# Spreading the ternary layout transfers over a whole cross attention, and giving GpSimd a quarter of a scan's C products

## The chip, the core and the metric

One core of a Trainium2 chip runs the whole kernel as one program. The metric is the time of one execution on the device in microseconds (us). Before the change it is 1816.34 us, the median of 3 runs (1815.04 to 1817.34).

The engines: TensorE (PE; its weight loads are PEld) multiplies matrices, VectorE (DVE) and ScalarE (ACT) work elementwise, GpSimd (POOL) too, and SyncE (SP) issues all transfers of this kernel on one queue.

## The reference, cut to what matters

The model has two layers over 256 tokens (8 batches of 32) of width 512. Each layer is a cross attention to a context of 8 x 512 tokens, a token mixer and a feed-forward stage. In the second layer the mixer is a selective scan, and the feed-forward stage has octonion weights rounded to three values:

```python
def step(state, xs):                       # the scan, D = 1024 channels, N = 16 states
    d_t, B_t, C_t, u_t = xs
    dA = jnp.exp(d_t[..., None] * A)
    state = dA * state + (d_t * u_t)[..., None] * B_t[:, None, :]
    y_t = jnp.einsum('bdn,bn->bd', state, C_t)
    return (state, y_t)
...
def ternary_dequant(W):                    # gate, up and down weights of the last stage
    scale = jnp.mean(jnp.abs(W))
    Wq = scale * jnp.clip(jnp.round(W / scale), -1.0, 1.0)
    ...
x = x + _L1_xattn_ref(_layernorm(x), ctx_4096, ...)
x = x + _L1_attn_ref(_layernorm(x), ...)
x = x + _L1_ffn_ref(_layernorm(x), ...)
```

## The kernel before, in words

The kernel is a row of stages, and each stage gives every engine its own list of instructions. Order between engines is kept by semaphores alone: an engine stops at a wait_ge until another has counted up far enough, and everything behind the wait in its list stands too. Float32 products are made of a high and a low half (split_matmul, L67 to L69): ScalarE copies the high half, and another engine subtracts it to get the low one.

**Ternary weights.** In the self-attention stage of layer 0 the rounded weights are stored to tern_scratch in DRAM. The last stage needs them as blocks laid out by octonion row and column. Ternary.spread (L1908) copies them from DRAM to DRAM, in 3 x 64 = 192 transfers of 42.5 KB, and takes a part number and the number of parts. Its transfers are read by load_in (L1922), in the scan stage (o_m_gate, o_m_up), and by load_down, in the last stage.

**Second cross attention** (stage_context, tag x1_c in the code, x_c in the views). The context comes in 64 chunks of 128 tokens, 4 for each of 8 batches (CHUNKS = 4). For a chunk, TensorE projects keys (kp, two groups) and values (vp, two groups) and transposes the keys (turn_keys, L810, to ktp). With each chunk of batch b it also does two heads of the attention of batch b - 1, so batch 0 has no attention beside it. SyncE loads chunk n (load_chunk, L548 to L551) when the low half of chunk n - 2 is made (ct_lo_done). ScalarE makes the high half of chunk n + 1 (make_hi, L597) in front of the squares of chunk n's keys (L602), and the scaled keys (khat, L674) come from these. The engines' lists are written out for the first pair of batches and put in a hardware loop over the other three pairs (over_batches). SyncE calls spread in the first pair only, after the loads of the third and fourth chunk of each batch, with 4 parts in all, so 48 transfers at each place. Other work of SyncE here is the store of a batch's attention (store, L566) and the loads of queries and latents (L556 to L560).

**Scan stage** (stage_scan). The 1024 channels are MC = 8 blocks k of 128, the 16 states PIECES = 4 pieces q of PN = 4. A piece is a tile of 128 x 1024 (4 states x 256 tokens); its number is at = 4 k + q.
- ScalarE makes dA(k, q) with 4 exps (L1686) into one of two PSUM buffers, when the scan of two pieces before is done. After the 4 pieces of a block it makes the high half w_hi(k) of the output weights (L1689, it waits for w_in), and then that of y of the block before (make_hi, L1674).
- GpSimd makes x(k, q) = du x B (L1716) into one of XR = 4 buffers, then w_lo(k) (L1719), then the low half of y of two blocks before (make_lo, L1704).
- VectorE scans (L1799) from dA and x into the one PSUM buffer h and multiplies by C (L1806) into one of HR = 3 buffers hc. finish(k - 1) (L1781, L1786), which adds D x u and multiplies by the gate, comes after the second piece of block k.
- TensorE adds the 4 states of a piece with a unit matrix (sums, L1628), and at the end multiplies y by the output weights (product), two blocks of it before the last sums.
- SyncE loads B and C, then o_m_gate and o_m_up (L1924, 2.7 MB each), then the output weights w_raw(k), 256 KB each in two buffers (L1604); from the third on it waits for w_lo(k - 2).

Of the kernel before, what the change touches and what calls it, by code (L numbers as in the profile page):

```python
# [458 lines left out]
def stage_context(c, tag, chunks, ocur, stored, proj, ctxT_dram, mask_dram, eps, w_hi, w_lo, q_dram, klat_dram, vlat_dram, o_dram,  # L459
# [9 lines left out]
    with ExitStack() as st:  # L469
# [72 lines left out]
        @block.sync  # L542
        def _(sp):
            if with_mask:
                for g in range(GRP):
                    sp.dma_start(mask[g * Q:(g + 1) * Q, :], mask_dram).then_inc(m_in, 16)

            def load_chunk(pair, par, t):  # L548
                n = chunk_no(pair, par, t)
                wait(sp, ct_lo_done, n - 1)  # L550
                sp.dma_start(ct_raw[:, t % 2], ctxT_dram[n]).then_inc(ct_in[t % 2], 16)  # L551

            def load_queries(pair, par):
                b = pair * 2 + par
                wait(sp, s_ready, (b - 1) * KVH)
                sp.dma_start(qcur[:, par], q_dram[b]).then_inc(q_in[par], 16)  # L556
                if with_latents:
                    wait(sp, o_ready, (b - 1) * KVH)
                    sp.dma_start(klat[:, par], klat_dram[b]).then_inc(q_in[par], 16)
                    sp.dma_start(vlat[:, par], vlat_dram[b]).then_inc(q_in[par], 16)  # L560

            def store(pair, par):

                b = pair * 2 + par
                sp.wait_ge(o_done, (b - 1) * KVH)
                sp.dma_start(o_dram[b - 2], ocur[:, par]).then_inc(o_out[par], 16)  # L566

            def run(pair, par):
                fill = spread if isinstance(pair, int) and pair == 0 else None
                if attends(pair, par):  # L570
                    load_chunk(pair, par, 0)
                    load_chunk(pair, par, 1)
                else:

                    for i in range(2):
                        sp.wait_ge(stored[i], 16 * Q_STORES // 2)
                if not (isinstance(pair, int) and pair == 0):
                    store(pair, par)
                load_queries(pair, par)
                for t in range(2, CHUNKS):  # L580
                    load_chunk(pair, par, t)
                    if fill:
                        fill(sp, par * 2 + t - 2, 4)

            over_batches(sp, run)
            for g in range(proj.ahead):
                proj.load(sp, g)
            store(B // 2, 0)
            store(B // 2, 1)
# [940 lines left out]
def stage_scan(c, wx, wdt, lnw, dt_bias, A, Dp, bc_dram, u, sg, wout_dram, ternary, m_gate, m_up, m_in):  # L1530
# [11 lines left out]
    with ExitStack() as st:  # L1542
# [12 lines left out]
        x = sb("sc_x", [P, XR, PN, TOK])  # L1555
        hc = sb("sc_hc", [P, HR, PN, TOK])
        ax = hc[:].rearrange("p r n t -> p (r n) t")[:, 0:MC, :]
        yT_hi, yT_lo = sb("m_yT_hi", [P, MC, TOK], F32R), sb("m_yT_lo", [P, MC, TOK], F32R)
# [17 lines left out]
        c_in = [sem(f"mp_c_in{q}") for q in range(PIECES)]  # L1576
        dA_done, reset, x_done, x0_done, h_done, hc_done, hc_used, y1_done, y2_done, hi_done, lo_done = (
            sem(f"sc_{n}") for n in ("dA_done", "reset", "x_done", "x0_done", "h_done", "hc_done", "hc_used",
                                     "y1_done", "y2_done", "hi_done", "lo_done"))
        w_in = [sem(f"sc_w_in{i}") for i in range(2)]  # L1580
# [26 lines left out]
        def _(pe):  # L1607
# [17 lines left out]
            def sums(k, q):  # L1625
                pe.wait_ge(hc_done, PIECES * k + q + 1)
                for n in range(PN):
# [27 lines left out]
        def _(act):  # L1655
# [21 lines left out]
            for k in range(MC):  # L1677
                act.wait_ge(d_done, k // 2 + 1)
                src = delta[:, k, :].rearrange("p (b t) -> p b t", t=Q)[:, :, 1:]
                for q in range(PIECES):  # L1680
# [6 lines left out]
                    last.then_inc(dA_done, 1)  # L1687
                act.wait_ge(w_in[k % 2], 16 * (k // 2 + 1))
                act.activation(w_hi[:, k, :], w_raw[:, k % 2], ACT.Copy).then_inc(w_hi_done, 1)  # L1689
                if k:  # L1690
                    make_hi(k - 1)
            make_hi(MC - 1)

        @block.gpsimd
        def _(pool):
# [6 lines left out]
            def make_lo(k):  # L1702
                pool.wait_ge(hi_done, k + 1)
                pool.tensor_tensor(yT_lo[:, k, :], y2[:, k % 2], yT_hi[:, k, :].bitcast(F32),  # L1704
                                   ALU.subtract).then_inc(lo_done, 1)

            pool.wait_ge(x0_done, EARLY)
            pool.wait_ge(du_done, MC // 2)
            for k in range(MC):
                for q in range(0 if k else EARLY, PIECES):  # L1710
# [3 lines left out]
                    if at >= XR:  # L1714
                        pool.wait_ge(h_done, at - XR + 1)
                    pool.tensor_tensor(x[:, at % XR], du[:, k, :].unsqueeze(1).to_broadcast([P, PN, TOK]),  # L1716
                                       b_all[:, piece(q), :], ALU.mult).then_inc(x_done, 1)
                pool.wait_ge(w_hi_done, k + 1)
                pool.tensor_tensor(w_lo[:, k, :], w_raw[:, k % 2], w_hi[:, k, :].bitcast(F32),  # L1719
                                   ALU.subtract).then_inc(w_lo_done, 1)  # L1720
                if k >= 2:
                    make_lo(k - 2)
            make_lo(MC - 2)
# [3 lines left out]
        def _(dve):  # L1727
# [61 lines left out]
            for k in range(MC):  # L1789
                for q in range(PIECES):  # L1790
# [3 lines left out]
                    else:  # L1794
                        dve.wait_ge(x_done, at - EARLY + 1)
                    dve.wait_ge(dA_done, at + 1)
                    if at:
                        dve.wait_ge(hc_done, at)
                    dve.tensor_tensor_scan(h[:], dA[at % 2][:], x[:, at % XR].rearrange("p n t -> p (n t)"), 0.0,  # L1799
# [3 lines left out]
                    if at >= HR:  # L1803
# [3 lines left out]
                                      c_all[:, piece(q), :], ALU.mult).then_inc(hc_done, 1)  # L1807
                    if k and q == 1:
                        finish(k - 1)
# [403 lines left out]
```

## Time and profile before

| | |
|---|---|
| median of 3 runs | 1816.34 us (1815.04 to 1817.34) |
| profiled execution | 1812.34 us, span 1810.6 us |
| PE busy | 1584.3 us (87%), x8286 |
| PEld busy | 1309.5 us (72%) |
| DVE busy | 945.7 us (52%), x1619 |
| ACT busy | 731.2 us (40%) |
| POOL busy | 628.8 us (35%) |
| transfers, queue q1 | 140.43 MB, 24.2% of 16 DMA engines |
| mean granted TensorE clock | 0.954 |
| second cross attention, chunks | about 892 to 1475 us of the span |
| scan stage | about 1597 to 1766 us |

The profiled execution is one execution; its time is 1.7 us over its span. Busy shares are means over stages with different limits, so a stage is read from its own stretch of the timeline. In a row of the timeline, the first number is the start and the second the busy time, in us; the bracket at its end is idle time of the engine just before it and what ended it. SPq rows are issues of transfers by SyncE.

### The profile page before, as it was taken

How to read it: one execution, taken by the hardware profiler on the slowest of the kernel's cores; microseconds unless marked ns; L12 is line 12 of the kernel's file. 1: busy time of each engine (PE TensorE's matmuls, PEld its weight loads, DVE VectorE, ACT ScalarE, POOL GpSimd, SP SyncE). 2: the span in 40 equal slices, each digit the busy share in tenths (PEclk: the TensorE clock that was granted, in tenths of full speed). 3: DMA queues.
4: the chain of work that ended last, by engine and by line, in shares of the span. 5: the costliest groups of instructions: out<-in, count | busy, mean ns of one | idle time of the engine just before them, and what ended most of it. 6: DMA issues, size and time to landing. Idle time of an engine off the chain costs nothing. (4 is left out here: it accounts for less than half of the span.)

```text
span 1810.6 us, 23700 instructions
## 1 busy us (share of the span) xinstructions
PE 1584.3 (87%) x8286; PEld 1309.5 (72%) x8286; DVE 945.7 (52%) x1619; ACT 731.2 (40%) x1419; POOL 628.8 (35%) x605
## 2 busy tenths in 40 slices
PE   6799999999999688788976999999999998855577
PEld 5578888888888566666755888888888876743457
DVE  5525555555555665547213444444444455668972
ACT  5434444444444353445313333343433344444422
POOL 4524434444344200116213333333333430126741
PEclk9999999999999998889998999999999999868998
DMA  7410101110120361546334211011010206442002
GB/s 272 147 34 18 42 9 45 41 41 12 41 87 0 97 215 72 186 163 208 112 74 92 66 53 41 12 46 35 23 46 6 87 12 206 143 164 83 18 0 74
DMA packets 99933, 141.41 MB, mean 78 GB/s; under 512 B 20513, under 2 KB 64705, under 8 KB 95761
## 3 DMA queue, kind: packets, MB, share of 16 engines
q1 hardware_dynamic: 99856, 140.43, 24.2%
q8 instruction: 44, 0.72, 0.2%
q14 instruction: 33, 0.26, 0.0%
HBM read 118.88 MB, written 29.88 MB: 82 GB/s over the span
## 5 line engine op out<-in xcount | busy, mean ns | idle before, releaser
L67 PE MATMUL x_c_kp<-x_w_hi,x_ct_hi 128*128 128x512 f32 x512 | 210.4, 411 | 11.9 <-POOL x_ct_lo L754 8.5
L67 PE MATMUL x_c_vp<-x_w_hi,x_ct_hi 128*128 128x512 f32 x512 | 212.9, 416 | 1.5 <-ACT x_c_vv L611 1.5
L760 POOL TENSOR_TENSOR x_c_krr<-x_c_kms,minus_half 128x4 f32<-128x4 f32 x128 | 128.9, 1007 | 226.3 <-DVE x_c_kms L669 226.0
L69 PE MATMUL x_c_kp<-x_w_hi,x_ct_lo 128*128 128x512 f32 x512 | 201.7, 394 | 0.0
L69 PE MATMUL x_c_vp<-x_w_hi,x_ct_lo 128*128 128x512 f32 x512 | 201.2, 393 | 0.0
L68 PE MATMUL x_c_vp<-x_w_lo,x_ct_hi 128*128 128x512 f32 x512 | 201.1, 393 | 0.0
L68 PE MATMUL x_c_kp<-x_w_lo,x_ct_hi 128*128 128x512 f32 x512 | 200.9, 392 | 0.0
L754 POOL TENSOR_TENSOR x_ct_lo<-x_ct_raw,x_ct_hi 128x512 fp32r<-128x512 f32 x62 | 79.4, 1281 | 339.2 <-ACT x_ct_hi L597 339.2
L611 ACT ACTIVATE x_c_vv<-x_c_vp 128x512 f32<-128x512 f32 x128 | 76.5, 598 | 297.5 <-PE x_c_vp L69 297.5
L602 ACT ACTIVATE x_c_ksq<-x_c_kp 128x512 f32<-128x512 f32 x128 | 76.6, 598 | 207.7 <-PE x_c_kp L69 206.1
L765 POOL TENSOR_TENSOR x_c_k_lo<-x_c_kT,x_c_k_hi 128x512 fp32r<-128x512 f32 x114 | 146.8, 1287 | 0.0
L840 PE MATMUL x_c_op<-x_c_pT,x_c_vv 128*128 128x128 f32 x1024 | 137.3, 277 | 1.0 <-DVE x_ocur L705 1.0
L840 PEld LDWEIGHTS x_c_op<-x_c_pT,x_c_vv 128*128 128x128 f32 x1024 | 130.5, 191 | 8.1 <-DVE x_c_pT L701 0.6
L666 DVE TENSOR_REDUCE x_c_kss<-x_c_ksq 128x4 f32<-128x512 f32 x128 | 86.3, 674 | 95.5 <-ACT x_c_ksq L602 95.1
L674 DVE TENSOR_TENSOR x_c_khat<-x_c_kp,x_c_krr 128x512 f32<-128x512 f32 x128 | 87.9, 687 | 88.8 <-POOL x_c_krr L760 88.8
L1628 PE MATMUL sc_yp<-sc_hc,ident 128*128 128x256 f32 x256 | 73.8, 438 | 63.3 <-DVE sc_hc L1806 63.2
L67 PEld LDWEIGHTS x_c_kp<-x_w_hi,x_ct_hi 128*128 128x128 f32 x512 | 96.9, 189 | 35.1 <-issue 14.1
L67 PEld LDWEIGHTS x_c_vp<-x_w_hi,x_ct_hi 128*128 128x128 f32 x512 | 97.0, 189 | 23.1 <-ACT x_c_vv L611 2.9
L1628 PEld LDWEIGHTS sc_yp<-sc_hc,ident 128*128 128x128 f32 x256 | 52.3, 215 | 84.7 <-DVE sc_hc L1806 65.2
L69 PEld LDWEIGHTS x_c_vp<-x_w_hi,x_ct_lo 128*128 128x128 f32 x512 | 96.7, 189 | 21.9
L69 PEld LDWEIGHTS x_c_kp<-x_w_hi,x_ct_lo 128*128 128x128 f32 x512 | 96.6, 189 | 21.9
L68 PEld LDWEIGHTS x_c_kp<-x_w_lo,x_ct_hi 128*128 128x128 f32 x512 | 97.2, 190 | 18.2
(303 smaller groups left out, 3564.5 us busy)
## 6 DMA issues: line engine op xcount, KB each, us to landing
x_ct_raw<-ctxT SPq DMA_DIRECT2D x64, 256.0 KB, 3.3
x_o_raw<-wo SPq DMA_DIRECT2D x64, 256.0 KB, 5.9
x_q_raw<-wq SPq DMA_DIRECT2D x14, 1024.0 KB, 6.5
x_q_raw<-wkv SPq DMA_DIRECT2D x8, 1024.0 KB, 5.5
q_scratch<-x_ocur SPq DMA_DIRECT2D x32, 256.0 KB, 2.3
x_c_qcur<-q_scratch SPq DMA_DIRECT2D x16, 512.0 KB, 4.1
o_scratch<-x_ocur SPq DMA_DIRECT2D x16, 512.0 KB, 3.0
x_o_oraw<-o_scratch SPq DMA_DIRECT2D x32, 256.0 KB, 3.6
```

The costliest lines, as they stand in the source:

```text
L67: pe.matmul(out, a_hi, b_hi, start=first, stop=False)
L68: pe.matmul(out, a_hi, b_lo, start=False, stop=False)
L69: return pe.matmul(out, a_lo, b_hi, start=False, stop=last)
L602: act.activation(ksq[:], kp[j][:], ACT.Square).then_inc(ksq_done, 1)
L611: act.activation(vv[:, par, t, j * COLS:(j + 1) * COLS], vp[:], ACT.Copy).then_inc(v_done, 1)
L666: dve.tensor_reduce(kss[:, j, :], ksq[:].rearrange("p (g n) -> p g n", g=GRP), AX.X, ALU.add).then_inc(kss_done, 1)
L674: dve.tensor_tensor(khat[:, j, :].rearrange("p (g n) -> p g n", g=GRP), kp[j][:].rearrange("p (g n) -> p g n", g=GRP), krr[:, j, :].unsque ...
L754: pool.tensor_tensor(ct_lo[:, slot], ct_raw[:, slot], ct_hi[:, slot].bitcast(F32), ALU.subtract).then_inc(ct_lo_done, 1)
L760: pool.tensor_tensor(krr[:, j, :], kms[:, j, :], c.minus_half[:, 0:GRP], ALU.pow).then_inc(krr_done, 1)
L765: pool.tensor_tensor(k_lo[:], kT[:, par, j, :], k_hi[:].bitcast(F32), ALU.subtract).then_inc(head_lo_done, 1)
L840: last = pe.matmul(op[:, 0:P], vv[:, par, k, j * HD:(j + 1) * HD], pT[:, slot, k * P:(k + 1) * P], start=k == 0, stop=k == CHUNKS - 1 and ...
L1628: last = pe.matmul(yp[k % 2][:], c.ident[:], hc[:, (PIECES * k + q) % HR, n, :], start=q == n == 0, stop=q == PIECES - 1 and n == PN - 1)
```

## The change

- spread is called in every load_chunk from the third chunk on, as part n - 2 of 62. SyncE's list in this stage is therefore written out for all 8 batches; the first cross attention has no spread and keeps the loop.
- In the scan, the fourth piece (q = 3, LAST) of blocks 0 to 6 is scanned into a new SBUF buffer hs, and GpSimd multiplies it by C (states), after the four x of the next block. A new semaphore hp_done counts these products. TensorE's sums of such a piece and VectorE's next scan into hs wait for it.
- GpSimd's w_lo(k - 1) and make_lo(k - 3) come behind states(k - 1) in block k. ScalarE makes w_hi(k), with its wait for w_in, after the first piece of block k, and make_hi(k - 2) after the second. VectorE's finish(k - 1) moves behind the third product of block k.

```diff
--- before.py
+++ after.py
@@ -549,6 +549,8 @@
                 n = chunk_no(pair, par, t)
                 wait(sp, ct_lo_done, n - 1)
                 sp.dma_start(ct_raw[:, t % 2], ctxT_dram[n]).then_inc(ct_in[t % 2], 16)
+                if spread and n >= 2:
+                    spread(sp, n - 2, B * CHUNKS - 2)
 
             def load_queries(pair, par):
                 b = pair * 2 + par
@@ -566,7 +568,6 @@
                 sp.dma_start(o_dram[b - 2], ocur[:, par]).then_inc(o_out[par], 16)
 
             def run(pair, par):
-                fill = spread if isinstance(pair, int) and pair == 0 else None
                 if attends(pair, par):
                     load_chunk(pair, par, 0)
                     load_chunk(pair, par, 1)
@@ -579,10 +580,12 @@
                 load_queries(pair, par)
                 for t in range(2, CHUNKS):
                     load_chunk(pair, par, t)
-                    if fill:
-                        fill(sp, par * 2 + t - 2, 4)
-
-            over_batches(sp, run)
+
+            if spread:
+                for b in range(B):
+                    run(b // 2, b % 2)
+            else:
+                over_batches(sp, run)
             for g in range(proj.ahead):
                 proj.load(sp, g)
             store(B // 2, 0)
@@ -1554,6 +1557,7 @@
         bcT = sb("mp_bcT", [2 * MN, TOK])
         x = sb("sc_x", [P, XR, PN, TOK])
         hc = sb("sc_hc", [P, HR, PN, TOK])
+        hs = sb("sc_hs", [P, PN, TOK])
         ax = hc[:].rearrange("p r n t -> p (r n) t")[:, 0:MC, :]
         yT_hi, yT_lo = sb("m_yT_hi", [P, MC, TOK], F32R), sb("m_yT_lo", [P, MC, TOK], F32R)
         w_raw = sb("sc_w_raw", [P, 2, D])
@@ -1574,9 +1578,10 @@
                  "ax_done", "e_done", "l_done", "d_done", "du_done"))
         b_in = [sem(f"mp_b_in{q}") for q in range(PIECES)]
         c_in = [sem(f"mp_c_in{q}") for q in range(PIECES)]
-        dA_done, reset, x_done, x0_done, h_done, hc_done, hc_used, y1_done, y2_done, hi_done, lo_done = (
+        dA_done, reset, x_done, x0_done, h_done, hc_done, hc_used, y1_done, y2_done, hi_done, lo_done, hp_done = (
             sem(f"sc_{n}") for n in ("dA_done", "reset", "x_done", "x0_done", "h_done", "hc_done", "hc_used",
-                                     "y1_done", "y2_done", "hi_done", "lo_done"))
+                                     "y1_done", "y2_done", "hi_done", "lo_done", "hp_done"))
+        LAST = PIECES - 1
         w_in = [sem(f"sc_w_in{i}") for i in range(2)]
         w_hi_done, w_lo_done, out_ready, summed = (sem(f"sc_{n}") for n in ("w_hi_done", "w_lo_done", "out_ready",
                                                                              "summed"))
@@ -1623,7 +1628,10 @@
                     last.then_inc(dl_ready, 1)
 
             def sums(k, q):
-                pe.wait_ge(hc_done, PIECES * k + q + 1)
+                if q == LAST and k < MC - 1:
+                    pe.wait_ge(hp_done, k + 1)
+                else:
+                    pe.wait_ge(hc_done, LAST * k + q + 1)
                 for n in range(PN):
                     last = pe.matmul(yp[k % 2][:], c.ident[:], hc[:, (PIECES * k + q) % HR, n, :],
                                      start=q == n == 0, stop=q == PIECES - 1 and n == PN - 1)
@@ -1685,10 +1693,12 @@
                         dst = dA[at % 2][:, n * TOK:(n + 1) * TOK].rearrange("p (b t) -> p b t", t=Q)[:, :, 1:]
                         last = act.activation(dst, src, ACT.Exp, scale=A[:, k, q * PN + n:q * PN + n + 1])
                     last.then_inc(dA_done, 1)
-                act.wait_ge(w_in[k % 2], 16 * (k // 2 + 1))
-                act.activation(w_hi[:, k, :], w_raw[:, k % 2], ACT.Copy).then_inc(w_hi_done, 1)
-                if k:
-                    make_hi(k - 1)
+                    if q == 0:
+                        act.wait_ge(w_in[k % 2], 16 * (k // 2 + 1))
+                        act.activation(w_hi[:, k, :], w_raw[:, k % 2], ACT.Copy).then_inc(w_hi_done, 1)
+                    if k >= 2 and q == 1:
+                        make_hi(k - 2)
+            make_hi(MC - 2)
             make_hi(MC - 1)
 
         @block.gpsimd
@@ -1703,6 +1713,20 @@
                 pool.wait_ge(hi_done, k + 1)
                 pool.tensor_tensor(yT_lo[:, k, :], y2[:, k % 2], yT_hi[:, k, :].bitcast(F32),
                                    ALU.subtract).then_inc(lo_done, 1)
+
+            def states(k):
+                at = PIECES * k + LAST
+                pool.wait_ge(h_done, at + 1)
+                if k == 0:
+                    pool.wait_ge(c_in[LAST], 16)
+                if at >= HR:
+                    pool.wait_ge(hc_used, at - HR + 1)
+                pool.tensor_tensor(hc[:, at % HR], hs[:], c_all[:, piece(LAST), :], ALU.mult).then_inc(hp_done, 1)
+
+            def weight_lo(k):
+                pool.wait_ge(w_hi_done, k + 1)
+                pool.tensor_tensor(w_lo[:, k, :], w_raw[:, k % 2], w_hi[:, k, :].bitcast(F32),
+                                   ALU.subtract).then_inc(w_lo_done, 1)
 
             pool.wait_ge(x0_done, EARLY)
             pool.wait_ge(du_done, MC // 2)
@@ -1715,11 +1739,13 @@
                         pool.wait_ge(h_done, at - XR + 1)
                     pool.tensor_tensor(x[:, at % XR], du[:, k, :].unsqueeze(1).to_broadcast([P, PN, TOK]),
                                        b_all[:, piece(q), :], ALU.mult).then_inc(x_done, 1)
-                pool.wait_ge(w_hi_done, k + 1)
-                pool.tensor_tensor(w_lo[:, k, :], w_raw[:, k % 2], w_hi[:, k, :].bitcast(F32),
-                                   ALU.subtract).then_inc(w_lo_done, 1)
-                if k >= 2:
-                    make_lo(k - 2)
+                if k:
+                    states(k - 1)
+                    weight_lo(k - 1)
+                if k >= 3:
+                    make_lo(k - 3)
+            weight_lo(MC - 1)
+            make_lo(MC - 3)
             make_lo(MC - 2)
             make_lo(MC - 1)
 
@@ -1794,8 +1820,15 @@
                     else:
                         dve.wait_ge(x_done, at - EARLY + 1)
                     dve.wait_ge(dA_done, at + 1)
+                    if q == LAST and k < MC - 1:
+                        if k:
+                            dve.wait_ge(hp_done, k)
+                        dve.tensor_tensor_scan(hs[:].rearrange("p n t -> p (n t)"), dA[at % 2][:],
+                                               x[:, at % XR].rearrange("p n t -> p (n t)"), 0.0, ALU.mult,
+                                               ALU.add).then_inc(h_done, 1)
+                        continue
                     if at:
-                        dve.wait_ge(hc_done, at)
+                        dve.wait_ge(hc_done, LAST * k + q)
                     dve.tensor_tensor_scan(h[:], dA[at % 2][:], x[:, at % XR].rearrange("p n t -> p (n t)"), 0.0,
                                            ALU.mult, ALU.add).then_inc(h_done, 1)
                     if k == 0:
@@ -1805,7 +1838,7 @@
                     dve.wait_ge(h_done, at + 1)
                     dve.tensor_tensor(hc[:, at % HR], h[:].rearrange("p (n t) -> p n t", n=PN),
                                       c_all[:, piece(q), :], ALU.mult).then_inc(hc_done, 1)
-                    if k and q == 1:
+                    if k and q == 2:
                         finish(k - 1)
             finish(MC - 1)
             dve.wait_ge(out_ready, 1)
```

`spread` itself is not changed:

```python
def spread(self, sp, part, parts):
    if part == 0:
        sp.wait_ge(self.stored, 16 * 6)
    for at in range(part * 3 * OC * OC // parts, (part + 1) * 3 * OC * OC // parts):
        ...
```

## Rows read from the trace of the kernel before

**Rows 1.** SyncE's timeline, first chunks of the second cross attention.
```profile
895.66 30.68 SPq L1915 DMA_DIRECT2D oct_in_scratch<-tern_scratch  x48
926.38 0.58 SPq L551 DMA_DIRECT2D x_ct_raw<-ctxT  x1
927.00 30.54 SPq L1915 DMA_DIRECT2D oct_in_scratch<-tern_scratch  x48
957.59 1.06 SPq L551 DMA_DIRECT2D x_ct_raw<-ctxT  x2
```

**Rows 2.** TensorE's timeline, key transposes of chunks 0 to 3, two per chunk.
```profile
900.04 0.60 PE L810 MATMUL x_c_ktp<-ident,x_c_khat 128*128 128x128 f32 x4
903.75 0.60 PE L810 MATMUL x_c_ktp<-ident,x_c_khat 128*128 128x128 f32 x4
912.38 0.60 PE L810 MATMUL x_c_ktp<-ident,x_c_khat 128*128 128x128 f32 x4
...
933.26 1.12 PE L810 MATMUL x_c_ktp<-ident,x_c_khat 128*128 128x128 f32 x4 [8.40 <-DVE x_c_khat L674]
938.27 0.60 PE L810 MATMUL x_c_ktp<-ident,x_c_khat 128*128 128x128 f32 x4
964.75 1.12 PE L810 MATMUL x_c_ktp<-ident,x_c_khat 128*128 128x128 f32 x4 [17.71 <-DVE x_c_khat L674]
969.41 0.60 PE L810 MATMUL x_c_ktp<-ident,x_c_khat 128*128 128x128 f32 x4
```

**Rows 3.** Stretch with the second gap: us, busy time by engine, PEclk, DMA share, GB/s.
```profile
950.00:975.00 25.00, 10.25 (x44) 8.55 (x45) 5.01 (x10) 8.58 (x16) 6.29 (x6) 0.66 0.51 117
```

**Rows 4.** A later batch's third chunk, its load and its use, and landings of L551.
```profile
1120.62 14.83 SPq L551 DMA_DIRECT2D x_ct_raw<-ctxT  x3
...
1132.96 0.62 ACT L597 ACTIVATE x_ct_hi<-x_ct_raw 128x512 fp32r<-128x512 f32 x1
...
DMA to landing us min/median/max: 2.5/3.1/5.1
```

**Rows 5.** Groups by line, 1640 to 1748 us: xcount | busy us, mean ns | idle before.
```profile
L1716 POOL TENSOR_TENSOR sc_x<-m_du,m_b 128x1024 f32<-128x1024 f32 x28 | 64.9, 2349 | 0.0
L1799 DVE TENSOR_TENSOR_SCAN sc_h<-sc_dA,sc_x 128x1024 f32<-128x1024 f32 x27 | 62.0, 2295 | 6.9 <-POOL sc_x L1716 4.4
...
L1719 POOL TENSOR_TENSOR sc_w_lo<-sc_w_raw,sc_w_hi 128x512 fp32r<-128x512 f32 x7 | 8.9, 1266 | 29.5 <-ACT sc_w_hi L1689 29.5
L1704 POOL TENSOR_TENSOR m_yT_lo<-sc_y,m_yT_hi 128x256 fp32r<-128x256 f32 x7 | 5.0, 723 | 0.0
```

**Rows 6.** VectorE's timeline in the scan, blocks 0 to 2.
```profile
1626.50 2.30 DVE L1799 TENSOR_TENSOR_SCAN sc_h<-sc_dA,sc_x 128x1024 f32<-128x1024 f32 x1
...
1630.26 2.30 DVE L1799 TENSOR_TENSOR_SCAN sc_h<-sc_dA,sc_x 128x1024 f32<-128x1024 f32 x1
...
1634.01 2.30 DVE L1799 TENSOR_TENSOR_SCAN sc_h<-sc_dA,sc_x 128x1024 f32<-128x1024 f32 x1
...
1642.02 2.30 DVE L1799 TENSOR_TENSOR_SCAN sc_h<-sc_dA,sc_x 128x1024 f32<-128x1024 f32 x1 [4.35 <-POOL sc_x L1716]
...
1661.80 2.30 DVE L1799 TENSOR_TENSOR_SCAN sc_h<-sc_dA,sc_x 128x1024 f32<-128x1024 f32 x1
1664.20 1.23 DVE L1806 TENSOR_TENSOR sc_hc<-sc_h,m_c 128x1024 f32<-128x1024 f32 x1
...
1666.20 2.29 DVE L1799 TENSOR_TENSOR_SCAN sc_h<-sc_dA,sc_x 128x1024 f32<-128x1024 f32 x1
```

**Rows 7.** ScalarE at the end of block 0, and the transfer ahead of w_raw.
```profile
1637.71 0.63 ACT L1689 ACTIVATE sc_w_hi<-sc_w_raw 128x512 fp32r<-128x512 f32 x1 [7.24 <-DMA sc_w_raw<-wout]
1638.25 3.19 ACT L1686 ACTIVATE sc_dA<-m_delta,m_A 128x248 f32<-128x248 f32 x8
...
o_m_up<-oct_in_scratch SPq DMA_DIRECT2D x1, 2720.0 KB, 21.8
```

**Rows 8.** VectorE's timeline, finish of the last block.
```profile
1756.33 0.49 DVE L1781 SCALAR_TENSOR_TENSOR sc_yp<-m_u,m_Dp,sc_yp 128x256 f32<-128x256 f32 x1 [4.45 <-PE sc_yp L1628]
```

## The prediction

> **What bounds the kernel now.** The order of reading was: the page (shares by engine, 40 slices), the chain of waits of SyncE, then the timeline of the two stretches that the diff touches. TensorE is busy for 87% of the span, so outside short stretches only its work and its idle time count. In the second cross attention the SyncE timeline shows the ternary transfers in blocks of 48 issues, and one block takes 30.68 us [rows 1]. A chunk without attention takes 12.34 us of TensorE (912.38 - 900.04) [rows 2], so a block is longer than two chunks. The load of chunk 3 stands behind the first block and is issued at 926.38, that of chunk 4 behind the second, at 957.59 [rows 1]. ScalarE waits for both loads before it squares the keys of the chunk before, and so TensorE stands still in front of the key transposes for 8.40 and for 17.71 us [rows 2]. The granted clock of the stretch with the second gap is 0.66 of full speed [rows 3].
>
> The scan is bound otherwise: VectorE does per piece a scan (2295 ns on average) and a C product of 1.22 us, with a distance of 3.76 us from scan to scan (1630.26 - 1626.50), and 4.40 us where finish() lies between (1666.20 - 1661.80) [rows 5, 6]. TensorE, ScalarE and GpSimd follow it. Its one long stop is at the second channel block: the scan there starts 8.01 us after the one before (1642.02 - 1634.01) [rows 6], because ScalarE waits 7.24 us for sc_w_raw [rows 7], and GpSimd's w_lo and x come after it.
>
> **Part 1, the spread transfers.** Now 3 or 4 issues (192 over 62 parts) follow each chunk load. By 30.68/48 = 0.64 us each this is 1.9 to 2.6 us of SyncE per chunk [rows 1]. The cover: at a batch's third chunk, where SyncE has least time (it waits for the store first), the load is issued at 1120.62 and ScalarE wants it at 1132.96 [rows 4], 12.3 us later; loads of this line landed after 5.1 us at most, also those issued between two blocks [rows 4]. The issues stand behind that load and ahead of the next one, which has a whole chunk of time. They stand ahead of the store too, but in SyncE's own wait for it. The same 192 transfers are merely later, and their readers are loads of the scan and of the stage behind it. The output weights' first loads come at most 4 issues later, and nobody reads them before the last chunk is done. So the loop written out costs nothing that I can find, and both gaps go.
> - Gaps: 8.40 + 17.71 = 26.11 us.
> - The clock after them: from first to second transpose of a chunk it takes 3.71 us undisturbed (903.75 - 900.04), 5.01 after the first gap and 4.66 after the second [rows 2]: 1.30 + 0.95 = 2.25 us.
> - Sum: **-28.4 us**. What is late next in these chunks is TensorE itself. The idle time at the head of each later pair of batches belongs to the other engines' loops and stays.
>
> **Part 2, the scan.** Removed from VectorE: 7 of 32 C products. Where scan follows scan, the distance falls from 3.76 to one scan. The trace has no such pair: it is between 2.2 (the overlap of neighbours that don't wait for each other) and 2.40 (scan to its own product, 1664.20 - 1661.80) [rows 6]; I take 2.30, nearest to the scan's own 2295 ns. The result goes to SBUF instead of PSUM; VectorE's other operations of this size show no difference that counts. Saved: 7 x (3.76 - 2.30) = **-10.2 us**, bounds -9.5 and -10.9.
>
> GpSimd's round grows by the product. The nearest rows are sc_x with the same shape, 2349 ns, and sc_w_lo with two full operands of half the size, 1266 ns, so 2.35 to 2.53 [rows 5]. Round: four sc_x at 2.35, 2.53, 1.27 and 0.72 = 13.9 us at most, against VectorE's new round 2 x 3.76 + 4.40 + 2.30 = 14.22. GpSimd just keeps up. With T as the end of scan (k-1, 3): x(k, 3) is done at T + 2.4, the product at T + 4.9; VectorE wants its buffer hs back at T + 11.9, TensorE's sums (k-1, 3) are done at T + 7 and finish(k-1), behind the third product, comes at T + 11. Behind TensorE's new wait stand the next block's sums, and VectorE waits for them only in the ring of hc at T + 9.8. So the new waits cost nothing; this is also why finish() is moved by one piece. make_hi and make_lo a round later stay within y2's two buffers. The load of w_raw(k) is issued after weight_lo(k-2), at T + 6 of that round, and wanted at T + 11.5.
>
> **The moved wait costs.** ScalarE waited for w_in after all four dA pieces of a block; now it waits after the first. For block 0 the transfer is behind 5.4 MB of o_m_gate and o_m_up in SyncE's queue, and w_hi(0) starts at 1637.71 [rows 7]. Behind that wait now stand dA(0, 1) to dA(0, 3). The exps follow at 1638.25, take half of 3.19 us for one piece [rows 7], and scan (0, 1) starts at 1639.9 instead of 1626.50 [rows 6]: **+13.4 us**. GpSimd's own wait for w_hi(0) moves behind x(1, 0), so the old stop goes: 8.01 - 3.76 = **-4.3 us**; 0.4 us of a late product two blocks later I count too. Landing is fixed by the queue ahead of it, so nothing shortens this.
>
> **The tail.** After the third product of the last block come sums, two output products and the last sums on TensorE; finish(7) waits 4.45 us for it [rows 8]. Thus what counts is when the third product of block 7 ends, and finish(6) no longer lies before it: -(4.40 - 3.76) = **-0.6 us**.
>
> Scan: 13.4 - 4.3 - 0.4 - 10.2 - 0.6 = **-2.1 us**. Check by absolute times: scan (0, 1) 1639.9, (1, 0) 3.76 + 3.76 + 2.30 later, six rounds of 14.22, two pieces: scan (7, 2) at 1742.6, against 1744.5 now.
>
> A rule speaks against the offload. VectorE's C products took 1.22 us whether GpSimd worked or not, and 27 scans averaged 2295 ns beside 28 sc_x that kept GpSimd busy 64.9 of 108 us [rows 5]; on this I count no slowing. The Trainium skill (Perfetto Trace Analysis, Optimizing Scalar/DVE Operations) warns that GpSimd and VectorE share an SBUF read port, so that offloading between the two might not help; by it the -10.2 would be 0. Its page SBUF — State Buffer (Who interferes with whom) limits this to VectorE instructions with two SBUF inputs, and the scan has dA in PSUM.
>
> **Sum.** -28.4 - 2.1 = -30.5 us. The profiled execution took 1812.34 us (span 1810.6), so it becomes 1781.8. It stands 4.0 under the median of 1816.34, which I carry over: **1785.8 us**.
>
> **Rivals.**
> - A, the moved wait doesn't bite: sc_w_raw is there when dA(0, 0) is done. Then 13.4 us more go: 1772.4. Against it: nothing in the diff moves the loads ahead of it. 7 in 100.
> - B, GpSimd and VectorE hinder each other, or the product on GpSimd takes over 2.9 us, from where its round is the longer one. If the offload gives nothing, 1785.8 + 10.2 = 1796.0. For it: only 0.3 us of slack; against it the even durations [rows 5]. 8 in 100.
> - C, the gaps aren't the issue order but the traffic, and stay as smaller ones in many chunks with the same sum: 1816.34 - 2.1 = 1814.2, no change. Against it: the load issued at 926.38, amid the transfers, let ScalarE go on after 3 us. It is also the case in which the spreading doesn't do what it says. 3 in 100.
> - D, slower than before: each chunk load comes late because 3 transfers stand before it in the one queue. The place is ScalarE's wait for ct_in in 62 chunks. At 1 us late per chunk it gives 1785.8 + 62 = 1847.8; it decides from (30.5 + 3.6)/62 = 0.55 us per chunk. To get there a load would have to land 12.3 us after its issue, against 5.1 at most. 2 in 100.
>
> **Numbers.** The forecast has 80 in 100 and its own range is 1781 to 1791 (bounds of the scan distance, 0.7; rounds of GpSimd up to 0.5 us over, 3; the execution's place in the run's spread of 2.3 us and its 4.0 under the median). With half of rival B inside it becomes 1780 to 1794, which leaves out A, C, D and a part of B, some 18 in 100. Measurement can tell about 0.2%, 3.6 us. Faster: forecast, A and B, 0.95; same: C, 0.03; slower: D, 0.02.
>
> **What would show it.** SyncE's timeline has 3 or 4 spread issues after each chunk load; the transposes of chunks 2 and 3 show no idle time and follow at 12.34 us, with clock 1.00 throughout. In the scan ScalarE has a long idle time, some 16 us, before w_hi(0) and scan (0, 1) starts some 17 us after scan (0, 0) (3.76 + 13.4); later rounds take 14.2 us; GpSimd has almost no idle time, its product takes 2.35 to 2.55. Wrong would be: a w_hi(0) wait under 5 us, scans over 2.35 us, rounds over 14.7, or a gap for x_ct_raw in the later chunks.

## The result and the profile after

The changed kernel takes 1783.88 us, the median of 4 runs (1781.5 to 1784.93), against 1816.43 for the kernel before in the same comparison. The ratio is 0.982, with a 95% interval of 0.9803 to 0.9837, so the time falls by 32.6 us, or 1.8%. 1785.8 was forecast, with 1780 to 1794 as the range. The span of the profiled execution is 1783.2 us, 27.4 under that of before. The page's shares of the kernel after:

```profile
PE 1588.7 (89%) x8286; PEld 1318.2 (74%) x8286; DVE 936.2 (53%) x1612; ACT 730.7 (41%) x1419; POOL 645.9 (36%) x612
```

TensorE's busy time is that of before within 5 us; what went is its idle time. VectorE has 7 instructions fewer and GpSimd 7 more.

One number of the texts above has to be put right first. A cross attention has 8 batches of 4 chunks, so 32 chunks and not 64 (64 is the count of both layers together), and `B * CHUNKS - 2` is 30 parts and not 62. Behind each chunk load stand 6 or 7 transfers, twice what the prediction said.

SyncE's timeline of the kernel after, first chunks of the second cross attention:

```profile
896.16 0.42 SPq L551 DMA_DIRECT2D x_ct_raw<-ctxT  x1
896.62 3.77 SPq L1948 DMA_DIRECT2D oct_in_scratch<-tern_scratch  x6
900.44 0.58 SPq L551 DMA_DIRECT2D x_ct_raw<-ctxT  x1
901.07 3.65 SPq L1948 DMA_DIRECT2D oct_in_scratch<-tern_scratch  x6
908.28 0.33 SPq L551 DMA_DIRECT2D x_ct_raw<-ctxT  x1
908.66 4.29 SPq L1948 DMA_DIRECT2D oct_in_scratch<-tern_scratch  x7
```

As in [rows 1], the first load shown is that of chunk 2. The load of chunk 3 is issued at 900.44 (926.38 before [rows 1]) and that of chunk 4 at 908.28 (957.59). TensorE's key transposes in the kernel after; the last two rows are the first transposes of chunks 3 and 4:

```profile
901.36 0.60 PE L813 MATMUL x_c_ktp<-ident,x_c_khat 128*128 128x128 f32 x4
905.08 0.60 PE L813 MATMUL x_c_ktp<-ident,x_c_khat 128*128 128x128 f32 x4
...
926.06 0.60 PE L813 MATMUL x_c_ktp<-ident,x_c_khat 128*128 128x128 f32 x4
929.79 0.60 PE L813 MATMUL x_c_ktp<-ident,x_c_khat 128*128 128x128 f32 x4
...
938.42 0.60 PE L813 MATMUL x_c_ktp<-ident,x_c_khat 128*128 128x128 f32 x4
...
952.37 0.60 PE L813 MATMUL x_c_ktp<-ident,x_c_khat 128*128 128x128 f32 x4
```

No row has a bracket, so TensorE has no idle time in front of them, where 8.40 and 17.71 us stood [rows 2], and the distance from chunk to chunk is 12.35 to 12.36 us ((926.06 - 901.36) / 2, and 938.42 - 926.06). The granted clock is 1.00, full speed, in both windows. Windows of the kernel after (us, busy time of PE, PEld, DVE, ACT, POOL, then PEclk, DMA share, GB/s), beside the granted clock of 0.66 in the stretch of [rows 3]:

```profile
925.00:950.00 25.00, 24.50 (x118) 19.88 (x117) 6.92 (x16) 11.41 (x21) 9.21 (x10) 1.00 0.24 71
950.00:975.00 25.00, 25.00 (x135) 20.79 (x135) 12.63 (x27) 9.63 (x21) 10.20 (x11) 1.00 0.11 30
```

The first transpose of the last chunk, before and after:

```profile
1466.04 0.60 PE L810 MATMUL x_c_ktp<-ident,x_c_khat 128*128 128x128 f32 x4
```
```profile
1438.86 0.60 PE L813 MATMUL x_c_ktp<-ident,x_c_khat 128*128 128x128 f32 x4
```

From the first transpose of chunk 0 to that of the last chunk it took 566.00 us before (1466.04 - 900.04) and takes 537.50 now (1438.86 - 901.36): 28.5 us less.

The scan. VectorE's timeline of the kernel after, blocks 0 and 1, and ScalarE's wait:

```profile
1596.78 2.29 DVE L1832 TENSOR_TENSOR_SCAN sc_h<-sc_dA,sc_x 128x1024 f32<-128x1024 f32 x1
...
1615.21 2.30 DVE L1832 TENSOR_TENSOR_SCAN sc_h<-sc_dA,sc_x 128x1024 f32<-128x1024 f32 x1 [14.81 <-ACT sc_dA L1694]
...
1622.52 2.28 DVE L1826 TENSOR_TENSOR_SCAN sc_hs<-sc_dA,sc_x 128x1024 f32<-128x1024 f32 x1
1624.71 2.27 DVE L1832 TENSOR_TENSOR_SCAN sc_h<-sc_dA,sc_x 128x1024 f32<-128x1024 f32 x1
...
1636.61 2.28 DVE L1826 TENSOR_TENSOR_SCAN sc_hs<-sc_dA,sc_x 128x1024 f32<-128x1024 f32 x1
```
```profile
1612.97 0.63 ACT L1698 ACTIVATE sc_w_hi<-sc_w_raw 128x512 fp32r<-128x512 f32 x1 [18.23 <-DMA sc_w_raw<-wout]
1613.50 3.19 ACT L1694 ACTIVATE sc_dA<-m_delta,m_A 128x248 f32<-128x248 f32 x8
```

The wait that was 7.24 us [rows 7] is 18.23 now, and VectorE stands for 14.81 us in front of its second scan. The second distance to see is the one between the third row and the fourth: scan follows scan at 2.19 us. A round of a block is 1636.61 - 1622.52 = 14.09 us, where it was 15.66. GpSimd's groups, 1625 to 1720 us (xcount | busy us, mean ns | idle before), to be read beside [rows 5]:

```profile
L1740 POOL TENSOR_TENSOR sc_x<-m_du,m_b 128x1024 f32<-128x1024 f32 x25 | 58.3, 2355 | 6.4 <-DVE sc_hs L1826 6.4
L1724 POOL TENSOR_TENSOR sc_hc<-sc_hs,m_c 128x1024 f32<-128x1024 f32 x7 | 16.4, 2349 | 0.0
L1826 DVE TENSOR_TENSOR_SCAN sc_hs<-sc_dA,sc_x 128x1024 f32<-128x1024 f32 x6 | 13.7, 2278 | 0.0
```

The figure by which the scan is compared below is the time from scan (0, 0) to scan (7, 2). It took 121.76 us (1744.51 - 1622.75) and takes 120.31 (1717.09 - 1596.78). The two rows of before, then scan (7, 2) of after:

```profile
1622.75 2.29 DVE L1799 TENSOR_TENSOR_SCAN sc_h<-sc_dA,sc_x 128x1024 f32<-128x1024 f32 x1
...
1744.51 2.29 DVE L1799 TENSOR_TENSOR_SCAN sc_h<-sc_dA,sc_x 128x1024 f32<-128x1024 f32 x1
```
```profile
1717.09 2.30 DVE L1832 TENSOR_TENSOR_SCAN sc_h<-sc_dA,sc_x 128x1024 f32<-128x1024 f32 x1
```

### The profile page after: what moved, and what is told of

Its sections match the earlier page's. It is cut to its first block and busy times, and to the rows that moved or that the text cites. A ratio compares the mean times of both kernels' runs of the same rounds, so it can differ in the third digit from the quotient of the medians.

```text
span 1783.2 us, 23594 instructions
## 1 busy us (share of the span) xinstructions
PE 1588.7 (89%) x8286; PEld 1318.2 (74%) x8286; DVE 936.2 (53%) x1612; ACT 730.7 (41%) x1419; POOL 645.9 (36%) x612
## 5 line engine op out<-in xcount | busy, mean ns | idle before, releaser
L67 PE MATMUL x_c_kp<-x_w_hi,x_ct_hi 128*128 128x512 f32 x512 | 210.1, 410 | 11.9 <-POOL x_ct_lo L757 8.5
L1636 PE MATMUL sc_yp<-sc_hc,ident 128*128 128x256 f32 x256 | 77.7, 474 | 58.8 <-POOL sc_hc L1724 33.0
L1636 PEld LDWEIGHTS sc_yp<-sc_hc,ident 128*128 128x128 f32 x256 | 61.4, 244 | 75.4 <-POOL sc_hc L1724 35.8
```

Of the source, the lines that this page charges most:

```text
L67: pe.matmul(out, a_hi, b_hi, start=first, stop=False)
L1636: last = pe.matmul(yp[k % 2][:], c.ident[:], hc[:, (PIECES * k + q) % HR, n, :], start=q == n == 0, stop=q == PIECES - 1 and n == PN - 1)
```

## The experiments

All ratios are to the kernel before, run in the same comparison; its median wanders from 1814.6 to 1818.1 us between comparisons, so ratios are compared and not medians.

**The two parts alone.** First the spreading with the scan of before, then the scan with SyncE's list of before:

```diff
# e1_spread_only: of the change, only
+                if spread and n >= 2:
+                    spread(sp, n - 2, B * CHUNKS - 2)
...
+            if spread:
+                for b in range(B):
+                    run(b // 2, b % 2)
# e2_scan_only: all of the change but this
```

> Only the spread transfers are changed as in the change; the scan is that of before. If the two gaps of the second cross attention were the order of the issues (my theory): the key transposes of chunks 1 to 3 follow at 12.3 us without idle time, the first chunk of the next pair is reached 28.5 us earlier, and the time is 28.4 us under before, 1788. If the traffic itself made them (rival C): smaller gaps spread over many chunks and a time of about 1814. The stretch between the cross attention and the scan lost 3.2 us in the changed kernel's profile; if the spreading causes this, it is lost here too.

Measured: ratio 0.9847 (0.9825 to 0.9868), 28 us. TensorE's transposes of chunks 1 to 3 (their first ones) in this kernel:

```profile
914.97 0.60 PE L813 MATMUL x_c_ktp<-ident,x_c_khat 128*128 128x128 f32 x4
...
927.33 0.60 PE L813 MATMUL x_c_ktp<-ident,x_c_khat 128*128 128x128 f32 x4
...
939.68 0.60 PE L813 MATMUL x_c_ktp<-ident,x_c_khat 128*128 128x128 f32 x4
```

The chunks stand at 12.36 and 12.35 us, and all 32 take 537.47 us, as in the changed kernel. The stretch from the last chunk's first transpose to the first scan, which was thought to have lost 3.2 us, takes 156.7 us before, 157.9 after and 153.6 here; over the profiles of all versions it lies between 153.6 and 157.9, with no order by kernel. Nothing shows that the change causes the difference.

> Only the scan is changed; SyncE's blocks of 48 transfers are those of before. My theory: scan (0, 1) starts some 18 us after scan (0, 0), scan follows scan at 2.2 us where the product went to GpSimd, and the whole is 1.5 to 2.5 us under before, about 1814.4. Rival A (the moved wait doesn't bite) gives 1800, rival B (the offload gives nothing because GpSimd and VectorE hinder each other) gives 1824.

Measured: ratio 0.9995 (0.9982 to 1.0007), so -0.9 us with an interval of -3.3 to +1.3. Both rivals lie outside, the forecast of -2.1 inside; but so does 0, so these runs don't show that the scan part gains anything. In its timelines the two gaps are back (TensorE) and the wait is long (ScalarE):

```profile
935.73 1.12 PE L810 MATMUL x_c_ktp<-ident,x_c_khat 128*128 128x128 f32 x4 [8.01 <-DVE x_c_khat L674]
...
967.33 1.12 PE L810 MATMUL x_c_ktp<-ident,x_c_khat 128*128 128x128 f32 x4 [18.10 <-DVE x_c_khat L674]
```
```profile
1643.90 0.63 ACT L1695 ACTIVATE sc_w_hi<-sc_w_raw 128x512 fp32r<-128x512 f32 x1 [18.82 <-DMA sc_w_raw<-wout]
```

From scan (0, 0) to (7, 2) it takes 120.76 us. The parts add up: 0.9847 + 0.9995 - 1 = 0.9842, against 0.982 for both, whose interval begins at 0.9803 and ends at 0.9837; the intervals overlap.

**The moved wait.** Once the transfers are put forward, once only the place where ScalarE waits for them is changed:

```diff
# e3_weights_first (SyncE, scan stage), on the changed kernel
+            for k in range(2):
+                sp.dma_start(w_raw[:, k % 2], wout_dram[k // DC][:, k % DC, :]).then_inc(w_in[k % 2], 16)
             ternary.load_in(sp, 0, m_gate, m_in)
             ternary.load_in(sp, 1, m_up, m_in)
-            for k in range(MC):
-                if k >= 2:
-                    sp.wait_ge(w_lo_done, k - 1)
+            for k in range(2, MC):
+                sp.wait_ge(w_lo_done, k - 1)
# e4_wait_in_block1 (ScalarE), on the changed kernel
-                    if q == 0:
+                    for j in {(1, 1): (0,), (1, 2): (1,)}.get((k, q), (k,) if k >= 2 and q == 0 else ()):
```

> The changed kernel, with the first two output weight transfers issued ahead of the two of 2.7 MB. My theory: ScalarE's wait for w_hi(0) shrinks from 18.2 us to under 4 (the transfers now land behind B and C, some 10 us after their issue), scan (0, 1) starts 4 to 6 us after scan (0, 0), and the time falls by 12 to 14.7 us against the changed kernel, to 1769 to 1772. If the wait costs nothing because VectorE would have waited for something else (the C pieces, x), the time stays at 1784.

Measured: ratio 0.9754 (0.9735 to 0.9774), median 1771.28 us. Run again in a later comparison (below) it was 0.9755. VectorE's timeline and ScalarE's wait:

```profile
1597.23 2.29 DVE L1833 TENSOR_TENSOR_SCAN sc_h<-sc_dA,sc_x 128x1024 f32<-128x1024 f32 x1
...
1602.77 2.30 DVE L1833 TENSOR_TENSOR_SCAN sc_h<-sc_dA,sc_x 128x1024 f32<-128x1024 f32 x1 [1.92 <-ACT sc_dA L1695]
```
```profile
1600.51 0.63 ACT L1699 ACTIVATE sc_w_hi<-sc_w_raw 128x512 fp32r<-128x512 f32 x1 [5.07 <-DMA sc_w_raw<-wout]
```

Scan (0, 1) follows at 5.54 us instead of 18.43. ScalarE still waits 5.07 us, more than the 4 expected, but VectorE feels 1.92 of it. From scan (0, 0) to (7, 2): 107.42 us, 12.9 under the changed kernel.

> The changed kernel, with the transfers in their order but ScalarE's w_hi(0) put behind the second piece of block 1 and w_hi(1) behind the third. If it is the place of the wait in ScalarE's list that costs 14.7 us: scan (0, 1) follows at 3.8 us, the wait for the transfer is at most 2 us, and the time is about 1770 to 1772. If the transfers of 2.7 MB slow the scan in another way (x, the exps), it stays above 1778.

Measured: ratio 0.9756 (0.9735 to 0.9777), median 1771.96 us. VectorE's first two scans, and ScalarE's row of w_hi(0), now in block 1:

```profile
1600.36 2.29 DVE L1832 TENSOR_TENSOR_SCAN sc_h<-sc_dA,sc_x 128x1024 f32<-128x1024 f32 x1
...
1604.11 2.30 DVE L1832 TENSOR_TENSOR_SCAN sc_h<-sc_dA,sc_x 128x1024 f32<-128x1024 f32 x1
```
```profile
1616.80 0.63 ACT L1698 ACTIVATE sc_w_hi<-sc_w_raw 128x512 fp32r<-128x512 f32 x1 [1.43 <-DMA sc_w_raw<-wout]
```

Nothing about the transfers was changed here, and they land as late as before (w_hi(0) starts 16.4 us after scan (0, 0), 16.2 in the changed kernel); still scan (0, 1) follows at 3.75 us and the figure for the scan is 105.62 us, 14.7 under the changed kernel. This shows that the place of the wait costs the time, not the traffic. By their ratios both versions are some 12 us under the changed kernel (0.9754 and 0.9756 against 0.982, from two comparisons); that of this one falls short of the 14.7 of its profile, and the intervals of 0.2% to either side are too wide to say more.

**How much GpSimd can carry.** The offloaded work was doubled:

```diff
# e5_product_longer (GpSimd, states), ahead of the product of hs
+                for i in range(2):
+                    if k or i:
+                        pool.wait_ge(hx_done, 2 * k + i)
+                    pool.tensor_tensor(w_lo[:, MC - 1, :]..., hs[:, 0:2], c_all[:, 0:2, :], ALU.mult).then_inc(hx_done, 1)
```

> The changed kernel with GpSimd's offloaded work doubled: two more products of 128x512 ahead of each product of hs, into a buffer that nobody reads before it is overwritten. GpSimd's round in the changed kernel is 13.8 us against 14.1 of VectorE. If GpSimd had next to no slack (my theory), its round becomes 16.3 and the rounds of blocks 1 to 6 each grow by about 2.2 us, 13 us in all: 1797. If there is hidden slack (x is made far enough ahead), under 5 us.

Measured: ratio 0.9891 (0.9861 to 0.9921). The version with blocks of 12 in the same comparison, whose scan is that of the changed kernel, has 0.9819, so this costs 13 us. In the trace the rounds of blocks 1 to 6 take 94.3 us together against 84.9 in the changed kernel, and the last three 16.0 to 16.4 each, as against 14.1; 2.6 us more are lost between scan (7, 2) and the end of the stage. GpSimd's timeline in one round, and VectorE's waits from 1640 to 1720 us:

```profile
1669.41 2.59 POOL L1728 TENSOR_TENSOR sc_w_lo<-sc_hs,m_c 128x512 fp32r<-128x512 f32 x2
1671.96 2.35 POOL L1730 TENSOR_TENSOR sc_hc<-sc_hs,m_c 128x1024 f32<-128x1024 f32 x1
1674.27 1.26 POOL L1736 TENSOR_TENSOR sc_w_lo<-sc_w_raw,sc_w_hi 128x512 fp32r<-128x512 f32 x1
1675.49 0.72 POOL L1715 TENSOR_TENSOR m_yT_lo<-sc_y,m_yT_hi 128x256 fp32r<-128x256 f32 x1
```
```profile
DVE sc_hc L1847 <- PE sc_yp L1637: 8.9, 5, 2.4
```

GpSimd works without a break. The wait by which VectorE feels it isn't for x or for hs, but in the ring of hc: its third product waits until TensorE has summed GpSimd's late one. In the changed kernel that wait is absent from VectorE's list in 1625 to 1715 us.

**Order of the issues or traffic.** The same 192 transfers in blocks of 24 or 12:

```diff
# e6_blocks_of_24, on the changed kernel
-                if spread and n >= 2:
-                    spread(sp, n - 2, B * CHUNKS - 2)
+                if spread and 2 <= n < 10:
+                    spread(sp, n - 2, 8)
# e6_blocks_of_12: 2 <= n < 18, 16 parts
```

> The changed kernel with the 192 transfers in 8 blocks of 24, after the loads of chunks 2 to 9. A block takes SyncE 15 to 18 us, a chunk without attention TensorE 12.3 us, one with attention 17.9. By the order of the issues, chunk loads fall behind in the first chunks and catch up only slowly: gaps of 1 to 6 us in all, 1785 to 1790. If the traffic made the gaps, its rate is the same as before the change and gaps of about half the old size appear, 13 us: 1797.

Measured: ratio 0.9831 (0.9805 to 0.9856); the trace tells more. All chunks take 541.17 us, 3.7 more than in the changed kernel, where the traffic theory wanted 13. ScalarE's high halves in this kernel:

```profile
931.60 0.63 ACT L600 ACTIVATE x_ct_hi<-x_ct_raw 128x512 fp32r<-128x512 f32 x1 [0.46 <-DMA x_ct_raw<-ctxT]
947.52 0.63 ACT L600 ACTIVATE x_ct_hi<-x_ct_raw 128x512 fp32r<-128x512 f32 x1 [1.91 <-DMA x_ct_raw<-ctxT]
967.44 0.63 ACT L600 ACTIVATE x_ct_hi<-x_ct_raw 128x512 fp32r<-128x512 f32 x1 [5.82 <-DMA x_ct_raw<-ctxT]
```
```profile
944.46 0.58 SPq L551 DMA_DIRECT2D x_ct_raw<-ctxT  x1
945.09 15.80 SPq L1948 DMA_DIRECT2D oct_in_scratch<-tern_scratch  x24
...
962.50 0.42 SPq L551 DMA_DIRECT2D x_ct_raw<-ctxT  x1
```

Each load that ScalarE waits for is one that SyncE issued late, behind a block: the wait that ends at 967.44 is for the load issued at 962.50. The lateness adds up before it is felt: the first four chunks still stand at 12.35 to 12.36 us, and the 3.7 us are lost in four later chunks, which take 18.4 to 19.3 us instead of 17.85.

> The changed kernel with the 192 transfers in 16 blocks of 12, after the loads of chunks 2 to 17. A block takes SyncE 8 to 9 us, less than any chunk. By the order of the issues no gap appears and the time is that of the changed kernel, 1784 within 3. If the rate of the traffic counts, the transposes of chunks 2 to 9 show waits for x_ct_raw.

Measured: ratio 0.9819 (0.9798 to 0.984), and all chunks take 537.49 us, the changed kernel's figure to 0.01. There the 192 transfers are issued over 16 chunks, about half of the change's 30, and nothing is felt.

**The old kernel with the transfers first, and the last stop removed.** The edit of e3 on the kernel before; and the same edit on the changed kernel together with ScalarE's w_hi(0) put behind the third piece of block 0 (`{(0, 2): (0,)}.get((k, q), (k,) if k >= 1 and q == 0 else ())`):

> The kernel before with one edit: the first two output weight transfers are issued ahead of the two of 2.7 MB. If the stop of 4.3 us at scan (1, 0) came from the transfer alone: from scan (0, 0) to scan (1, 0) 15.0 us instead of 19.3, the late product two blocks later goes too (0.4), and the time is 4.6 us under before, ratio 0.9975. If x or B caused it, the stop stays.

Measured: ratio 0.9967 (0.9951 to 0.9984), -6.0 us with the expected -4.6 inside the interval. Scan (0, 0) and scan (1, 0) of this kernel are 15.06 us apart (19.27 before), so the stop was the transfer's; the product two blocks later is still late.

```profile
1629.08 2.29 DVE L1800 TENSOR_TENSOR_SCAN sc_h<-sc_dA,sc_x 128x1024 f32<-128x1024 f32 x1
...
1644.14 2.30 DVE L1800 TENSOR_TENSOR_SCAN sc_h<-sc_dA,sc_x 128x1024 f32<-128x1024 f32 x1
```

> The changed kernel with the two output weight transfers issued first and ScalarE's w_hi(0) behind the third piece of block 0. No engine waits for them any more: scan (0, 1) follows at 3.8 us, from scan (0, 0) to scan (7, 2) it takes 105.6 us, as where the wait was put into block 1, and the time is 1.8 us under the version with the transfers first alone: ratio to before 0.974.

> The version with the transfers first alone, run beside the one that also moves w_hi(0): ratio to before 0.9754 as before, 1.8 us above the other.

Measured: 0.9759 (0.9735 to 0.9783) for the version with both edits and 0.9755 (0.9733 to 0.9777) for the one with the transfers first alone. The expected 1.8 us between them don't show in the times. The traces have 105.63 us for the scan, as expected, against 107.16, but 1.5 us are less than these runs can tell apart. Beside the old kernel with the transfers first (117.57 us), the offload, with finish(6) off the last path, is worth 117.57 - 105.63 = 11.9 us of scan when nothing waits for the weights. This is a difference of two profiles. The ratios agree with it roughly: 0.9967 - 0.9759 is 38 us, of which the spreading is 28, so some 10 are left.

## Why the prediction was right, and where it was off

**The gaps.** -28.4 us was forecast for the cross attention; the trace gives 566.00 - 537.50 = 28.5, and the version with the spreading alone 28 us by its ratio. The term for the clock holds too: after the second gap the distance from chunk 3 to chunk 4 was 14.84 us (979.59 - 964.75), now it is 13.95 (952.37 - 938.42), so 0.89 less, where 0.95 had been read as lost. The cause is a load that SyncE can't issue because it is in a block of issues. The blocks of 24 and 12 show it: with blocks of 15.1 to 17.7 us, longer than a chunk without attention (12.35), 3.7 us are lost, and with blocks of 12 nothing. The step "3 or 4 issues follow each chunk load" was wrong by the miscount of the chunks. It is 192 / 30 x 0.64 = 6.4 x 0.64 = 4.1 us of SyncE per chunk; of the 12.3 us of cover (1132.96 - 1120.62 [rows 4]) still nothing was missed, and blocks of 12, twice as long again, are hidden too. Rival D's working was off by the same factor: with 30 parts it would have decided from 34.1 / 30 = 1.1 us per chunk, so it was less likely than said.

**The scan.** -2.1 us was forecast from scan (0, 0) to (7, 2); the profiles give 120.31 - 121.76 = -1.45 and the version alone -0.9 within 2.3. Term by term:
- The moved wait: +13.4 forecast, 18.43 - 3.75 = +14.7 measured. The mechanism was right and the size off, because the landing was taken from one execution. w_hi(0) starts, with the landing, 15.0 us after scan (0, 0) there, 16.2 in the changed kernel's profile, 15.9 with the spreading alone and 16.6 with the scan alone.
- The old stop, -4.3: right (8.01 against 3.76; with the transfers first it is gone in the old kernel too, at 3.79). The late product two blocks later was counted as gone, but a distance of 4.11 us is there in the changed kernel too, one scan further on: 0.4 that did not come.
- The offload: 7 x 1.46 forecast. Scan to scan is 2.20 us and not 2.30, the value at the bound and not the one I took, so 7 x 1.56; with small changes of the neighbouring distances a round fell from 15.66 to 14.09, where 14.22 was forecast.
- finish(6) off the last path: -0.6 forecast, 8.15 - 7.49 = 0.66 measured over the last two distances.

The whole is thus one large gain that the change made in the cross attention, and in the scan a gain of some 16 us (offload, old stop) of which the moved wait took back nearly all. That the scan's sum came within 0.7 us is partly luck: 1.3 us too little for the wait and 0.4 for the late product stood against some 0.7 too little for the offload and 0.2 to 0.3 of small changes that no term had.

The rule on the shared port is that of the Trainium skill, in Perfetto Trace Analysis (Optimizing Scalar/DVE Operations) and SBUF — State Buffer (Who interferes with whom). It changed nothing in the scan: the scans that write to SBUF while GpSimd works averaged 2278 ns, and GpSimd's product 2349. By the second of these pages of the Trainium skill, a VectorE instruction with at most one SBUF input, outside the two-port modes, doesn't contend with GpSimd, and one with two SBUF inputs contends with a GpSimd instruction that reads SBUF. The scan has only the first kind: one operand of every scan and product of VectorE is in PSUM. The second kind is in the same trace, in the stage before the scan, where VectorE multiplies one SBUF tensor and adds another while GpSimd makes mi_wl:

```profile
1548.01 6.97 DVE L1507 SCALAR_TENSOR_TENSOR mi_acc<-mi_ux,m_conv_w,mi_acc 128x248 f32<-128x248 f32 x6
...
1555.66 2.62 DVE L1507 SCALAR_TENSOR_TENSOR mi_acc<-mi_ux,m_conv_w,mi_acc 128x248 f32<-128x248 f32 x6
```
```profile
1548.98 4.86 POOL L1472 TENSOR_TENSOR mi_wl<-mi_raw,mi_wh 128x2048 fp32r<-128x2048 f32 x1 [14.98 <-ACT mi_wh L1444]
```

The same six instructions take 6.97 us beside GpSimd's product and 2.62 without it; one of them alone takes 4.82 us where their median is 0.47, and it ends 0.26 us after GpSimd's product. The trace of before has the same stop (6.98 and 2.62 us). So the two engines can hinder each other in this kernel, and the scan escapes it. That it escapes because of where its operands lie agrees with the Trainium skill, but no run here moves one of these operands to show it.

**The rest.** The span fell by 27.4 us and not by 30.5: 28.5 and 1.45 came, and 0.5 at the tail (scan (7, 2) to the end of the stage), but the second cross attention began 1.3 us later, the stages between took 1.2 more, and the last stage 0.5 more. The versions' profiles show that these stretches vary by as much with no edit in them. The median of the timed runs came out at 1783.9, 1.9 under the forecast. This closeness is partly luck as well: the profile of before stood 4.0 us under its median and that of after stands 1.0 over its own, so the same change reads as 27.4 us by the spans and 32.6 by the medians, with the forecast of 30.5 between.

## What to carry to other kernels

A queue that issues transfers in order is a list like any engine's: count its issues per stretch as time, and keep a block shorter than the shortest stretch of work whose load stands behind it. When a wait is moved forward in an engine's list, ask when its semaphore is counted up at the first pass, not in the steady round; here that wait cost 14.7 us once and hid an offload worth 11.9. Before work is moved to a second engine, write down both rounds: at 13.8 against 14.1 us it fits, and 2.5 us more per round already cost 13. And look where the operands lie: beside a GpSimd instruction, one VectorE instruction with two SBUF inputs took 4.82 us instead of 0.47, while those with one input in PSUM kept their time.

The best version found is the change with the two output weight transfers issued ahead of the two large ones: 0.9754 and 0.9755 of the time before, in two comparisons.

## What the runs showed that had not been expected

- Two VectorE scans that don't wait for each other start 2.20 us apart though each takes 2.27 to 2.28 (2278 ns on average into SBUF, 2290 into PSUM).
- GpSimd's product of two full operands took 2349 ns, its product with a repeated operand 2355: the repeated operand saves nothing at this shape, and the estimate of 2.53 from the half-size row was too high.
- The two 256 KB transfers, issued ahead of the 2.7 MB ones, still landed only some 10.5 us after their issue (issued from 1590.01 on, w_hi(0) starts at 1600.51), behind the eight transfers of B and C.
- VectorE stands still beside GpSimd in places that the change doesn't touch. In the stage before the scan two of its instructions take 4.82 and 4.23 us instead of 0.47 and 0.41. In the second cross attention of before, 28 of the 64 scalings of the softmax (L694, 128x544) take 1.03 to 1.16 us instead of 0.50. All 28 start after GpSimd's k_lo has begun and end some 0.30 us after it; where VectorE's scaling starts first, it takes its 0.50 us. These scalings have one SBUF input only; what mode VectorE runs them in, the trace doesn't show. What a saving there is worth was not tried.
